# Four-image-pair attention at the end of a fused block: values transposed two steps later, and six column products regrouped

## The chip, the cores and the metric

The kernel runs on one core of one Trainium2 chip. The metric is the device time of one execution in microseconds (us), the median of several runs. The profile is one further execution, recorded instruction by instruction.

## The reference

One residual chain of four layers works on x of shape (16, 64, 16, 16) in float32: a dynamic convolution with channel and spatial gates, a linear-attention layer with a pyramid, a masked 3x3 convolution, and an area attention. Each is `x = x + layer(group_norm(x))`. The change touches only the last one:

```
qk = bn(w_qk @ x);  vv = bn(w_v @ x)                 # 1x1 convolutions
pp = bn(depthwise_conv5x5(vv, w_pe))                 # positions
# each image's 256 tokens in 4 areas of 64, 8 heads of 8 channels
attn = softmax(q^T k / sqrt(8))                      # per area and head, 64 x 64
o = attn @ v
y = bn(w_proj @ (o + pp))
```

## The kernel before, in words

Two images lie on the 128 partitions as one *tile* t (0 to 7), and two tiles form a *pair* j (0 to 3, `CH` is 4). The last layer is a loop written out over `NT` = 32 *steps* w, eight for each pair; r8 is w modulo 8, r is w modulo 4. The eight steps of a pair are called a round here, counted from 0: round 1 is steps 8 to 15. Each engine has its own copy of the loop, in its own program order, and the engines meet in semaphores. No scheduler moves anything.

One step handles one eighth of a pair's scores. Its chain goes through three engines:

- TensorE (PE): `scores3(t)` makes the scores of four steps at once, in a burst of 32 matrix passes (L771) into four PSUM banks, at every fourth step.
- VectorE (DVE): `softmax_max(w)` (L1262), then `softmax_in(w)` (L1269) subtracts the maximum and frees the scores' bank. The next burst waits for all four banks.
- ScalarE (ACT): `exp3(w)` (L1562).
- PE: `probs_T(w)` transposes the exponentials (L781), two steps later in its order. All but two of them go to a single PSUM bank, ring "T".
- ACT: `probs_out(w)` (L1568) copies the result out, which frees bank T. ACT's order in step w is `probs_out(w - 2)`, then `exp3(w)`, then what else the step holds.
- PE: `values3(w)` multiplies by the values (L799), four steps later than the score's own step.

After four steps a tile's sum is complete. DVE's `normalise` (L1279, L1281) divides it, PE's `back3` (L810) transposes it, DVE's `add_pos` (L1293) adds the positions, PE's `out3` (L816) projects, DVE's `add_out3` (L1301) adds the residual and the result is stored. `back3`, `out3`, the keys and queries of the next pair, and the values' transposes all share one PSUM bank, ring "M": each waits until the one ahead was read.

Two more streams run in each round for a pair:

- The values of the next pair are computed at r8 = 2. GpSimd (POOL) flattens them (L1683), `block3_v` on PE transposes them (four passes, L743), and ACT's `values_in` writes them out in four copies (L1549). The first `values3` of a pair, four steps into its round, is the first reader.
- The 5x5 depthwise convolution of the positions is split: PE takes the upper rows (L753), POOL the lowest row (L1695, L1700), and DVE one column, as eight *column taps* for a pair (four rows dy, two tiles q; L1256). `positions(j)` (L1242) must come before them, at step 8(j+1)+1. `add_pos` of tile 2j is at step 8(j+1)+6 and that of tile 2j+1 at 8(j+1)+10.

Of the kernel before, what the change touches and what calls it, by code (L numbers as in the profile page):

```python
# [22 lines left out]
W = 16  # L23
HW = W * W
CH = NP // 2
# [7 lines left out]
NT = NP * AREA  # L33
# [38 lines left out]
def columns(j):  # L72

    return 4 if j + 1 < CH else 5


def level_step(jj, s):
# [15 lines left out]
def pos_step(j):  # L93

    return 4 if j + 1 < CH else 2
# [40 lines left out]
def program(nc, x_in, const_in, weight_in, param_in, out):  # L136
    F32 = mybir.dt.float32
    ALU = mybir.AluOpType
# [9 lines left out]
    with ExitStack() as ctx:  # L148
        def sb(name, cols, dt=F32):
            return ctx.enter_context(nc.sbuf_tensor(name, [P, cols], dt))[:, :]  # L150
# [6 lines left out]
        def bank(n, a=0, b=512):  # L157
            return psum[:, n * 512 + a:n * 512 + b]
# [23 lines left out]
        v_pad = sb("v_pad", NP * 400).rearrange("p (t y x) -> p t y x", t=NP, y=20)  # L182
# [27 lines left out]
        pe_w, pe4_w = sm(25), sm(10)  # L210
# [75 lines left out]
        def values_of(t):  # L286
# [5 lines left out]
        acc, opp, yout = (xn_pad.rearrange("p t y x -> p (t y x)")[:, a * HW:b * HW].rearrange("p (s n) -> p s n", n=HW)  # L292
                          for a, b in ((0, 4), (4, 6), (6, 10)))
# [68 lines left out]
        def _(pe):  # L362
# [373 lines left out]
            def block3_v(j, kind):  # L736

                pe.wait_ge(flat_ready, j + 1)
                n = claim(pe, ("va", j), va_ready, 4 * (j + 1), kind)
                for q in range(2):  # L740
                    for a2 in range(2):
                        at = (2 * q + a2) * 128
                        last = tr(bank(n, at, at + 128), v_flat[:, q, a2 * 128:a2 * 128 + 128], ident)  # L743
                last.then_inc(va_mm, 1)
# [14 lines left out]
            def scores3(t):  # L759

                j = t // 2
                if t % 2 == 0:
                    pe.wait_ge(q3_ready, j + 1)
                    pe.wait_ge(km_ready, HG * (j + 1))
                banks = [claim(pe, ("s", 4 * t + r), ssub_ready, 4 * t + r + 1, "S") for r in range(4)]
                for a2 in range(2):
                    for c in range(2):
                        a = 4 * (t % 2) + 2 * a2 + c
                        for r in range(4):
                            rows = slice(32 * r, 32 * r + 32)  # L770
                            last = mm(bank(banks[r], a2 * 256, a2 * 256 + 256)[64 * c:64 * c + 64, :],  # L771
                                      q3[rows, j % 2, a, :], km[rows, j % 2, a, :, :].rearrange("p h m -> p (h m)"),
                                      start=True, stop=True, tile_position=(32 * r, 64 * c))
                            if a2 == 1 and c == 1:
                                last.then_inc(s_mm, 1)
# [59 lines left out]
            for w in range(NT):  # L835
                t, r = divmod(w, 4)
                j, r8 = divmod(w, 8)
                if r == 0 and t >= 1:
                    scores3(t)
                if w >= 2:  # L840
                    probs_T(w - 2)
                if w == 3:
                    group_means(3, 1, "o")
                if w >= 4:
                    values3(w - 4)
                if r == 1 and t >= 3:
                    back3(t - 3)
                if r == 3 and t >= 3:
                    out3(t - 3)
                if j + 1 < CH and r8 == 2:  # L850
                    keys_values3(j + 1, "pos")
                if j + 1 < CH and r8 == 4:
                    queries3(j + 1)
                if r8 == 6 and j + 1 < CH:
                    block3_v(j + 1, "M")
                if 0 <= r8 - pos_step(j) < columns(j):
                    block3_pos(j, r8 - pos_step(j))
            probs_T(NT - 2)
# [14 lines left out]
        def _(dve):  # L873
            v = nc.vector
# [367 lines left out]
                v.tensor_tensor(acc[:, s:s + 2, :].rearrange("p s n -> p (s n)"), bank(where[("pe", j)]),  # L1242
                                low[:, 2 * j:2 * j + 2, :].rearrange("p t n -> p (t n)"), ALU.add).then_inc(acc_ready, 1)

            def column_tap(j, dy):

                if dy == 0:
                    dve.wait_ge(diag_ready, 1)
                for q in range(2):
                    t = 2 * j + q  # L1250
                    if dy == 0:
                        dve.wait_ge(acc_ready, j + 1)
                    else:
                        dve.wait_ge(acc_step, 8 * j + 2 * (dy - 1) + q + 1)
                    a = acc[:, t % 4, :].rearrange("p (y x) -> p y x", y=W)
                    v.scalar_tensor_tensor(out=a, in0=v_pad[:, t, dy:dy + W, 4:4 + W], scalar=pe_w[:, 5 * dy + 4:5 * dy + 5],  # L1256
                                           in1=a, op0=ALU.mult, op1=ALU.add).then_inc(acc_step, 1)

            def softmax_max(w):
                dve.wait_ge(s_mm, w + 1)  # L1260
# [24 lines left out]
            def add_pos(t):  # L1285
                dve.wait_ge(oT_mm, t + 1)
                if t // 2 + 1 < CH:
                    dve.wait_ge(acc_step, 8 * (t // 2) + 6 + t % 2 + 1)
                else:
                    dve.wait_ge(acc_ready, CH)  # L1290
                if t >= 2:
                    dve.wait_ge(y3out_mm, t - 1)
                v.scalar_tensor_tensor(out=opp[:, t % 2, :], in0=bank(where[("oT", t)], 0, HW), scalar=bn_t[:, BNPE:BNPE + 1],  # L1293
                                       in1=acc[:, t % 4, :], op0=ALU.add, op1=ALU.add).then_inc(opp_ready, 1)
# [18 lines left out]
            for w in range(NT):  # L1313
                t, r = divmod(w, 4)
                if r == 0 and t >= 2:
                    normalise(t - 2)
                if r == 0 and t >= 4:
                    add_out3(t - 4)
                if r == 2 and t >= 3:
                    add_pos(t - 3)  # L1320
                softmax_max(w)
                if w >= 9 and w % 8 == 1:
                    positions(w // 8 - 1)
                softmax_in(w)
                if w >= 10 and 2 <= w % 8 < 6:
                    column_tap(w // 8 - 1, w % 8 - 2)
                if w == 1:
                    stats3(1, 1)
                if w == 2:
                    gn_variance(3, 1)  # L1330
                if w == 3:
                    gn_coefs(3, 1)
                if w in (4, 5, 6, 7):
                    gn_apply(3, w, xn3[:, w, :])
# [13 lines left out]
        def _(act):  # L1348
            a = nc.scalar
# [182 lines left out]
            def block3_v(j):  # L1532
                act.wait_ge(kv3_mm, j + 1)
                a.activation(v_pad[:, 2 * j:2 * j + 2, 2:18, 2:18],
                             bank(where[("v3", j)]).rearrange("p (t y x) -> p t y x", t=2, y=W), ACT.Identity,
                             scale=bn_s[:, BNV:BNV + 1], bias=bn_t[:, BNV:BNV + 1]).then_inc(v3_ready, 1)

            def values_in(j, c):

                act.wait_ge(va_mm, j + 1)  # L1540
                if j == 0:
                    act.wait_ge(values_filled, 6)
                    act.wait_ge(zero3_ready, 4)
                src = bank(where[("va", j)])[64 * c:64 * c + 64, :].rearrange("p (a g h d) -> p a g h d", a=4, g=8, h=2)
                at = 8 * (j % 2)
                for hh in range(2):
                    own = va_half[j // 2][64 * hh:64 * hh + 64, at + c:at + 8:2, :, :, :]
                    dst = own.rearrange("p t b (g h) e -> p t (b g) h e", h=2)
                    a.activation(dst[:, :, :, hh, 0:8], src[:, :, :, hh, :], ACT.Copy).then_inc(va_ready, 1)  # L1549
# [14 lines left out]
            def probs_out(u):  # L1564
                act.wait_ge(e3T_mm, u + 1)
                if u >= NE:
                    act.wait_ge(o_mm, u - NE + 1)
                a.activation(e3T[:, u % NE, :], bank(where[("e3T", u)]), ACT.Copy).then_inc(e3T_ready, 1)  # L1568
# [13 lines left out]
            for w in range(NT + 2):  # L1582
                j, r8 = divmod(w, 8)
                if w >= 2:
                    probs_out(w - 2)
                if w < NT:
                    exp3(w)
                if w < 2:
                    values_in(0, w)
                if j + 1 < CH:  # L1590
                    if r8 == 2:
                        block3_k(j + 1)
                        block3_v(j + 1)
                    if r8 == 4:
                        block3_q(j + 1)
                    for h in {3: (0, 1), 4: (2,), 5: (3,)}.get(r8, ()):
                        masked_keys(j + 1, h)
                    if r8 == 6:
                        values_in(j + 1, 0)
                        values_in(j + 1, 1)  # L1600


        @block.gpsimd
# [305 lines left out]
```

## Time and profile before

| What | Value |
|---|---|
| median of 3 runs (lowest to highest) | 253.86 us (253.28 to 254.6) |
| the profiled execution's own time | 252.46 us |
| its span in the trace | 250.3 us |
| PE matrix passes busy | 215.2 us, 86% of the span |
| DVE busy | 173.9 us, 69% |
| ACT busy | 141.9 us, 57% |
| POOL busy | 88.6 us, 35% |

The span is what the trace covers; the execution's own time is 2.16 us longer. A busy share is a mean over layers that have different limits. The attention loop begins with the burst of scores at 152.94 us; what matters for the change lies between 172 and 245 us.

### The profile page before, as it was taken

The page shows a single profiled execution, that of the slowest core. Times are in us where ns is not written, and L with a number is a line of the kernel's source. Part 1 is how long each engine was busy: PE and PEld are TensorE (multiplying, and loading weights), DVE is VectorE, ACT ScalarE, POOL GpSimd, SP SyncE. Part 2 cuts the span into 40 slices and gives each one's busy share as a digit, 9 for nine tenths or more (in the row PEclk, how much of TensorE's full clock was granted, in tenths as well). Part 3 has the DMA queues.
Part 4 walks back from the last instruction along what each step waited for, and adds up shares of the span by engine and source line. Part 5 has one row for each costly group of instructions (what it writes and reads, how often), then busy time and mean ns, then how long its engine had stood idle before and what let it go on. Part 6 is the DMA issues. An engine that isn't in the chain of part 4 may idle for free. (4 is left out here: it accounts for less than half of the span.)

```text
span 250.3 us, 6507 instructions
## 1 busy us (share of the span) xinstructions
PE 215.2 (86%) x2518; PEld 143.5 (57%) x2518; DVE 173.9 (69%) x483; ACT 141.9 (57%) x352; POOL 88.6 (35%) x94
## 2 busy tenths in 40 slices
PE   7889798858799879988978998489989899899993
PEld 6655664537674656678857754345654455465471
DVE  3564543467887596097888667567699599879952
ACT  8324288833385489789730213958586577744530
POOL 7441000000111133011010118099959919998000
PEclk9997999997999999999999999769999999999996
DMA  6930000000000000000000004555025204620002
GB/s 170 409 137 3 1 3 1 3 0 0 3 0 0 1 3 0 0 4 3 3 1 3 3 3 108 128 119 124 0 58 130 56 3 94 144 67 3 24 22 63
DMA packets 6190, 11.84 MB, mean 47 GB/s; under 512 B 1552, under 2 KB 3728, under 8 KB 5904
## 3 DMA queue, kind: packets, MB, share of 16 engines
q1 hardware_dynamic: 5888, 11.17, 16.4%
q8 instruction: 20, 0.33, 0.6%
q10 hardware_dynamic: 272, 0.26, 0.3%
q14 instruction: 10, 0.08, 0.1%
HBM read 4.48 MB, written 1.05 MB: 22 GB/s over the span
## 5 line engine op out<-in xcount | busy, mean ns | idle before, releaser
L1627 POOL TENSOR_TENSOR small<-small 128x4 f32<-128x4 f32 x8 | 8.2, 1021 | 95.9 <-DVE small L911 95.9
L1695 POOL TENSOR_SCALAR region<-v_pad,small 128x512 f32<-128x512 f32 x20 | 32.2, 1617 | 0.0
L1562 ACT ACTIVATE region<-region 128x512 f32<-128x512 f32 x32 | 20.1, 629 | 13.6 <-DVE region L1269 13.6
L1262 DVE TENSOR_REDUCE smax<-psum 128x8 f32<-128x512 f32 x32 | 21.8, 682 | 7.9 <-PE psum L771 7.9
L1568 ACT ACTIVATE region<-psum 128x512 f32<-128x512 f32 x32 | 19.0, 593 | 13.8 <-PE psum L781 13.7
L781 PEld LDWEIGHTS psum<-const,region 128*128 128x128 f32 x128 | 14.1, 145 | 19.3 <-issue 13.1
L781 PE MATMUL psum<-const,region 128*128 128x128 f32 x128 | 21.6, 293 | 1.8 <-ACT region L1562 1.0
L1269 DVE TENSOR_TENSOR region<-psum,smax 128x512 f32<-128x512 f32 x32 | 22.1, 691 | 1.0
L799 PEld LDWEIGHTS psum<-region 128*64 128x64 f32 x512 | 17.6, 137 | 6.1 <-issue 6.1
L799 PE MATMUL psum<-region 128*64 128x18 f32 x512 | 20.7, 214 | 0.4 <-DVE region L1281 0.4
L1700 POOL TENSOR_TENSOR region<-region 128x512 f32<-128x512 f32 x16 | 20.4, 1277 | 1.3
L753 PE MATMUL psum<-region,w 128*32 128x512 f32 x136 | 18.6, 617 | 0.0
L705 PE MATMUL psum<-xn_pad,weight 64*64 64x256 f32 x288 | 17.8, 379 | 0.0
L1416 ACT ACTIVATE X<-psum,small 128x256 f32<-128x256 f32 x8 | 3.4, 471 | 22.4 <-PE psum L705 22.4
L1445 ACT ACTIVATE region<-psum 128x512 f32<-128x512 f32 x20 | 11.0, 626 | 7.2 <-PE psum L546 7.2
L1256 DVE SCALAR_TENSOR_TENSOR xn_pad<-v_pad,small,xn_pad 128x256 f32<-128x256 f32 x24 | 15.0, 665 | 0.0
L892 DVE BATCH_NORM_STATS2 small<-X 128x6 f32<-128x256 f32 x32 | 12.2, 418 | 3.6 <-DMA X<-x 3.1
L368 PE MATMUL psum<-zeros 128*128 128x128 f32 x68 | 13.5, 355 | 1.0 <-DVE zeros L931 1.0
L568 PE MATMUL psum<-region,const 128*128 128x512 f32 x32 | 14.3, 598 | 0.0
L705 PEld LDWEIGHTS psum<-xn_pad,weight 64*64 64x64 f32 x288 | 11.8, 132 | 4.1 <-issue 1.1
L771 PE MATMUL psum<-region 32*64 32x256 f32 x256 | 9.9, 418 | 3.6 <-DVE region L1269 2.8
L368 PEld LDWEIGHTS psum<-zeros 128*128 128x128 f32 x68 | 11.6, 255 | 2.2 <-issue 1.1
(181 smaller groups left out, 469.3 us busy)
## 6 DMA issues: line engine op xcount, KB each, us to landing
region<-v_pad SPq DMA_DIRECT2D x64, 90.0 KB, 2.2
weight<-weight_in SPq DMA_DIRECT2D x1, 1504.0 KB, 11.7
const<-const_in SPq DMA_DIRECT2D x1, 1042.0 KB, 8.6
out<-xn_pad SPq DMA_DIRECT2D x16, 64.0 KB, 2.0
X<-x SPq DMA_DIRECT2D x3, 256.0 KB, 6.3
weight<-weight_in SPq DMA_DIRECT2D x1, 694.0 KB, 6.1
X<-x ACTq DMA_DIRECT2D x1, 256.0 KB, 3.7
const<-const_in SPq DMA_DIRECT2D x1, 64.0 KB, 3.5
```

What stands on the lines that cost most here:

```text
L368: mm(bank(n, 256, 384), zeros, zeros, start=True, stop=True)
L705: last = mm(bank(where[("het", j, b)], 0, HW)[C * p:C * p + C, :], hetW[rows, tap, :], xn_pad[rows, 2 * j + p, dy:dy + W, dx:dx + W], star ...
L753: last = mm(bank(n)[32 * c:32 * c + 32, :], w4[:, c % 2, dx, :], v4[:, j % 2, c, :].rearrange("p (t y x) -> p t y x", t=2, y=20)[:, :, 0:W ...
L781: last = tr(bank(n, q * 128, (q + 1) * 128), e3[:, w % NE, q * 128:(q + 1) * 128], ident)
L799: last = mm(dst[half, a2, 1 - b, h:h + 2, :].rearrange("p h e -> p (h e)"), e3T[:, w % NE, at + 64 * c:at + 64 * c + 64], values_of(t)[:, ...
L1256: v.scalar_tensor_tensor(out=a, in0=v_pad[:, t, dy:dy + W, 4:4 + W], scalar=pe_w[:, 5 * dy + 4:5 * dy + 5], in1=a, op0=ALU.mult, op1=ALU.a ...
L1262: v.tensor_reduce(smax[:, w, :], src, X_AXIS, ALU.max).then_inc(smax_ready, 1)
L1269: v.tensor_tensor(s_sub[:, w % NE, :].rearrange("p (h m) -> p h m", h=HEADS), src, smax[:, w, :].unsqueeze(2).broadcast_to([P, HEADS, AP_] ...
L1562: a.activation(e3[:, u % NE, :], s_sub[:, u % NE, :], ACT.Exp, scale=HD ** -0.5).then_inc(e3_ready, 1)
L1568: a.activation(e3T[:, u % NE, :], bank(where[("e3T", u)]), ACT.Copy).then_inc(e3T_ready, 1)
L1695: g_.tensor_scalar(total if i == 0 else part, win, w_i, None, ALU.mult).then_inc(low_product, 1)
L1700: g_.tensor_tensor(total, total, part, ALU.add).then_inc(low_ready, 1)
```

## The change

On PE, `block3_v(j)` leaves the end of step 8j - 2 and stands directly behind the burst `scores3(2j)` of step 8j (for j = 1, 2, 3). On ACT, the four copies `values_in(j, ..)` leave the end of step 8j - 2 and stand in step 8j between `probs_out` and `exp3`. On DVE, the eight taps of pair 0 and of pair 1, before two in each of the steps r8 = 2, 3, 4, 5, become 1, 2, 1, 1 in those steps and three (all of the second tile) in r8 = 7. Those of pair 2 stay, and pair 3 has none. Nothing is added or removed.

```
+def column_steps(j):
+    if j + 2 < CH:
+        return {2: [(0, 0)], 3: [(0, 1), (1, 0)], 4: [(0, 2)], 5: [(0, 3)], 7: [(1, 1), (1, 2), (1, 3)]}
+    return {2 + dy: [(0, dy), (1, dy)] for dy in range(4)}
+
+def column_place(j, q, dy):
+    return [tap for n in sorted(column_steps(j)) for tap in column_steps(j)[n]].index((q, dy))
...
@@ tensor engine's loop
                 if r == 0 and t >= 1:
                     scores3(t)
+                if r8 == 0 and j:
+                    block3_v(j, "M")
                 if w >= 2:
                     probs_T(w - 2)
...
-                if r8 == 6 and j + 1 < CH:
-                    block3_v(j + 1, "M")
...
@@ vector engine's loop
                 softmax_in(w)
-                if w >= 10 and 2 <= w % 8 < 6:
-                    column_tap(w // 8 - 1, w % 8 - 2)
+                if w >= 8:
+                    for q, dy in column_steps(w // 8 - 1).get(w % 8, ()):
+                        column_tap(w // 8 - 1, q, dy)
...
@@ add_pos
-                    dve.wait_ge(acc_step, 8 * (t // 2) + 6 + t % 2 + 1)
+                    dve.wait_ge(acc_step, 8 * (t // 2) + column_place(t // 2, t % 2, 3) + 1)
...
@@ scalar engine's loop
                 if w >= 2:
                     probs_out(w - 2)
+                if w < NT and j and r8 == 0:
+                    values_in(j, 0)
+                    values_in(j, 1)
                 if w < NT:
                     exp3(w)
...
-                    if r8 == 6:
-                        values_in(j + 1, 0)
-                        values_in(j + 1, 1)
```

The line numbers of the changed kernel are 12 higher on PE, 10 higher in DVE's loop and 11 higher on ACT. The orders below show places in the program, without times.

ACT, from step 6 to step 9, before. L1562 is `exp3`, L1568 `probs_out`, L1549 the four copies of `values_in`; the first row is `exp3(6)`:

```order
L1562 ACTIVATE region<-region 128x512
L1549 ACTIVATE region<-psum 64x4x8x8 x4
L1568 ACTIVATE region<-psum 128x512
L1562 ACTIVATE region<-region 128x512
L1568 ACTIVATE region<-psum 128x512
L1562 ACTIVATE region<-region 128x512
L1568 ACTIVATE region<-psum 128x512
L1562 ACTIVATE region<-region 128x512
```

The same place of the changed kernel (L1573 `exp3`, L1579 `probs_out`, L1560 the copies):

```order
L1573 ACTIVATE region<-region 128x512
L1579 ACTIVATE region<-psum 128x512
L1573 ACTIVATE region<-region 128x512
L1579 ACTIVATE region<-psum 128x512
L1560 ACTIVATE region<-psum 64x4x8x8 x4
L1573 ACTIVATE region<-region 128x512
L1579 ACTIVATE region<-psum 128x512
L1573 ACTIVATE region<-region 128x512
```

The copies moved from behind `exp3(6)` to between `probs_out(6)` and `exp3(8)`.

PE, from step 14 to step 17, before. L743 is `block3_v(2)`, L753 the position passes, L816 `out3(0)`, L771 the burst `scores3(4)`, and pairs of L781 and L799 are `probs_T` and `values3`:

```order
L743 MATMUL psum<-const,region 128x128 x4
L753 MATMUL psum<-region,w4 32x512 x4
L781 MATMUL psum<-const,region 128x128 x4
L799 MATMUL psum<-region 64x18 x8
L816 MATMUL psum<-xn_pad,weight 128x256
L753 MATMUL psum<-region,w4 32x512 x4
L771 MATMUL psum<-region 64x256 x16
L781 MATMUL psum<-const,region 128x128 x4
L799 MATMUL psum<-region 64x18 x8
L781 MATMUL psum<-const,region 128x128 x4
```

The same place of the changed kernel (L755 is `block3_v(2)`, L828 `out3(0)`, L783 the burst):

```order
L765 MATMUL psum<-region,w4 32x512 x4
L793 MATMUL psum<-const,region 128x128 x4
L811 MATMUL psum<-region 64x18 x8
L828 MATMUL psum<-xn_pad,weight 128x256
L765 MATMUL psum<-region,w4 32x512 x4
L783 MATMUL psum<-region 64x256 x16
L755 MATMUL psum<-const,region 128x128 x4
L793 MATMUL psum<-const,region 128x128 x4
L811 MATMUL psum<-region 64x18 x8
L793 MATMUL psum<-const,region 128x128 x4
```

The four transposes went from ahead of `out3(0)` to behind the burst; nothing else changed places.

DVE, steps 13 to 16, before. L1256 are the taps of step 13, L1293 is `add_pos(0)`, L1279 and L1281 are `normalise(2)`, L1301 is `add_out3(0)`:

```order
L1256 SCALAR_TENSOR_TENSOR xn_pad<-v_pad,small,xn_pad 128x256 x2
L1293 SCALAR_TENSOR_TENSOR xn_pad<-psum,small,xn_pad 128x256
L1262 TENSOR_REDUCE smax<-psum 128x8
L1269 TENSOR_TENSOR region<-psum,smax 128x512
L1262 TENSOR_REDUCE smax<-psum 128x8
L1269 TENSOR_TENSOR region<-psum,smax 128x512
L1279 RECIPROCAL orec<-psum 128x32
L1281 TENSOR_TENSOR region<-psum,orec 128x256
L1301 SCALAR_TENSOR_TENSOR xn_pad<-psum,small,X 128x256
L1262 TENSOR_REDUCE smax<-psum 128x8
```

The same place of the changed kernel (L1266 the taps, L1303 `add_pos`, L1289, L1291 and L1311 the rest):

```order
L1266 SCALAR_TENSOR_TENSOR xn_pad<-v_pad,small,xn_pad 128x256
L1303 SCALAR_TENSOR_TENSOR xn_pad<-psum,small,xn_pad 128x256
L1272 TENSOR_REDUCE smax<-psum 128x8
L1279 TENSOR_TENSOR region<-psum,smax 128x512
L1272 TENSOR_REDUCE smax<-psum 128x8
L1279 TENSOR_TENSOR region<-psum,smax 128x512
L1266 SCALAR_TENSOR_TENSOR xn_pad<-v_pad,small,xn_pad 128x256 x3
L1289 RECIPROCAL orec<-psum 128x32
L1291 TENSOR_TENSOR region<-psum,orec 128x256
L1311 SCALAR_TENSOR_TENSOR xn_pad<-psum,small,X 128x256
```

One tap is left in step 13, and three stand in step 15 ahead of `normalise(2)` and `add_out3(0)`.

## Rows read from the trace of the kernel before

**Rows 1.** The page's chain that ended last: its shares by engine.
```profile
PE 10%; DVE 1%; issue 1%; ACT 1%; DVEq 0%; ACTq 0%
```

**Rows 2.** Waits of PE, 168 to 238 us: us in total, times, longest.
```profile
PE psum L799 <- DVE region L1281: 0.4, 2, 0.2
```

**Rows 3.** Timeline, PE, steps 9 and 10: start, us, instruction, idle before.
```profile
179.20 0.63 PE L781 MATMUL psum<-const,region 128*128 128x128 f32 x4 [0.20 <-ACT region L1568]
...
180.60 0.63 PE L781 MATMUL psum<-const,region 128*128 128x128 f32 x4 [0.20 <-ACT region L1568]
```

**Rows 4.** Timeline, ACT, steps 8 and 9, then steps 14 and 15.
```profile
178.45 0.60 ACT L1568 ACTIVATE region<-psum 128x512 f32<-128x512 f32 x1 [2.04 <-PE psum L781]
179.34 0.63 ACT L1562 ACTIVATE region<-region 128x512 f32<-128x512 f32 x1 [0.29 <-DVE region L1269]
179.88 0.58 ACT L1568 ACTIVATE region<-psum 128x512 f32<-128x512 f32 x1
...
194.79 1.64 ACT L1549 ACTIVATE region<-psum 64x256 f32<-64x256 f32 x4
196.46 0.60 ACT L1568 ACTIVATE region<-psum 128x512 f32<-128x512 f32 x1
```

**Rows 5.** Timeline, PE, steps 11 to 13.
```profile
183.34 0.65 PE L799 MATMUL psum<-region 128*64 128x18 f32 x16
184.69 1.12 PE L771 MATMUL psum<-region 32*64 32x256 f32 x32 [0.70 <-DVE region L1269]
...
186.57 0.65 PE L799 MATMUL psum<-region 128*64 128x18 f32 x16 [0.18 <-DVE region L1281]
...
190.42 0.44 PE L810 MATMUL psum<-const,region 128*128 128x128 f32 x2
```

**Rows 6.** Timeline, PE, steps 15 and 16.
```profile
195.19 0.65 PE L799 MATMUL psum<-region 128*64 128x18 f32 x16
196.58 0.67 PE L816 MATMUL psum<-xn_pad,weight 128*128 128x256 f32 x2 [0.75 <-ACT region L1549]
...
198.22 1.12 PE L771 MATMUL psum<-region 32*64 32x256 f32 x32
```

**Rows 7.** Timeline, PE, steps 18 to 26.
```profile
202.12 0.62 PE L781 MATMUL psum<-const,region 128*128 128x128 f32 x4
...
205.80 0.67 PE L816 MATMUL psum<-xn_pad,weight 128*128 128x256 f32 x2 [0.29 <-ACT region L1529]
206.59 1.12 PE L771 MATMUL psum<-region 32*64 32x256 f32 x32
...
218.49 0.67 PE L816 MATMUL psum<-xn_pad,weight 128*128 128x256 f32 x2 [0.75 <-ACT region L1549]
...
224.01 0.62 PE L781 MATMUL psum<-const,region 128*128 128x128 f32 x4
```

**Rows 8.** The taps' line alone: ns min/median/max, first and last start us.
```profile
L1256 DVE SCALAR_TENSOR_TENSOR xn_pad<-v_pad,small,xn_pad x24: 471/608/1132, 182.3 to 234.5; 128x256 f32<-128x256 f32 x24
```

**Rows 9.** Timeline, DVE, steps 12 to 16.
```profile
187.67 1.97 DVE L1256 SCALAR_TENSOR_TENSOR xn_pad<-v_pad,small,xn_pad 128x256 f32<-128x256 f32 x2
...
192.43 0.47 DVE L1293 SCALAR_TENSOR_TENSOR xn_pad<-psum,small,xn_pad 128x256 f32<-128x256 f32 x1
...
195.88 0.36 DVE L1279 RECIPROCAL orec<-psum 128x32 f32<-128x32 f32 x1 [0.33 <-PE psum L799]
196.27 0.42 DVE L1281 TENSOR_TENSOR region<-psum,orec 128x256 f32<-128x256 f32 x1
197.29 0.48 DVE L1301 SCALAR_TENSOR_TENSOR xn_pad<-psum,small,X 128x256 f32<-128x256 f32 x1 [0.59 <-PE psum L816]
```

**Rows 10.** The page's groups: POOL's products, mean ns of one.
```profile
L1695 POOL TENSOR_SCALAR region<-v_pad,small 128x512 f32<-128x512 f32 x20 | 32.2, 1617 | 0.0
```

**Rows 11.** Stretch 160 to 165 us: length, busy of each engine, granted clock, DMA.
```profile
160.00:165.00 5.00, 2.94 (x34) 2.19 (x38) 1.84 (x6) 3.55 (x7) 2.56 (x2) 0.51 0.49 114
```

**Rows 12.** Timeline, PE, the burst of step 4 in that stretch.
```profile
163.84 2.01 PE L771 MATMUL psum<-region 32*64 32x256 f32 x32 [2.06 <-DVE region L1269]
```

More of the change, by code:

```diff
@@ L1243, in positions, with column_tap @@
                                 low[:, 2 * j:2 * j + 2, :].rearrange("p t n -> p (t n)"), ALU.add).then_inc(acc_ready, 1)
-            def column_tap(j, dy):
+            def column_tap(j, q, dy):
+                t = 2 * j + q
                 if dy == 0:
                     dve.wait_ge(diag_ready, 1)
[L1249 to L1257, printed above, removed]
+                    dve.wait_ge(acc_ready, j + 1)
+                else:
+                    dve.wait_ge(acc_step, 8 * j + column_place(j, q, dy - 1) + 1)
+                a = acc[:, t % 4, :].rearrange("p (y x) -> p y x", y=W)
+                v.scalar_tensor_tensor(out=a, in0=v_pad[:, t, dy:dy + W, 4:4 + W], scalar=pe_w[:, 5 * dy + 4:5 * dy + 5],
+                                       in1=a, op0=ALU.mult, op1=ALU.add).then_inc(acc_step, 1)
             def softmax_max(w):
```

## The prediction

> **What bounds the kernel now.** I read the chain that ended last, then the waits, then the timeline of the attention loop, engine by engine. The chain is followed back only over the end of the execution, and of what it covers there PE holds 10% of the span and every other engine 1% or less [rows 1]: passes of PE, one behind another. So in the loop a microsecond that PE loses or gains before step 26 reaches the end, unless a wait takes it back. The reader is to look for PE's few holes, and for what ends each.
>
> There are two kinds in the places that the change touches. ACT's copies of the values hold up `out3` in steps 15 and 23, 0.75 us each [rows 6, 7], because `out3` shares bank M with the values' transposes. DVE is late with the scores of step 11, so the burst of step 12 waits 0.70 us [rows 5]. Smaller: `values3` waits for `normalise`, 0.4 us in two times, 0.2 us at most [rows 2]; `out3(1)` waits 0.29 us for the keys and the burst behind it a little [rows 7].
>
> From step 26 on PE has no hole until the tail. `probs_T(24)`, at 224.01 us [rows 7], is the place at which I take the sum.
>
> **The moved values, the cost.** In step 8j PE now issues the transposes behind the burst, then `probs_T`. What PE saves two steps before, it pays here: four transposes are about 0.6 us, so `probs_T(6)` stays where it was. Behind it ACT does `probs_out(6)` at 178.45 as before [rows 4]. Then come the four copies, then `exp3(8)`, then `probs_out(7)`.
>
> - After the start of a `probs_out`, ACT's next instruction can start 0.50 us later (its 0.60 us overlap a little): 178.95.
> - The copies take 1.64 us; from their start to the next start are 1.67 us (194.79 to 196.46) [rows 4]. So `exp3(8)` starts at 180.62, against 179.34.
> - From its start to that of `probs_out(7)` are 0.54 us, which itself takes 0.58 us [rows 4]: done at 181.74. Before it was done at 180.46, and PE's `probs_T(8)` began 0.14 us later, at 180.60 [rows 3]. Bank T has one place, so `probs_T(8)` now waits until 181.88.
>
> The cost is **1.28 us** of PE, at the third `probs_T` behind the burst. It arises three times (j = 1, 2, 3): before nothing covers it, as PE already waits for bank T there, 0.20 us each at 179.20 and 180.60 [rows 3]. The cover that ACT had in step 8j - 2, where it copied beside PE's long position passes, is what the change gives up. Queued behind PE's wait are `values3(6)` and the projections of the next keys, and ACT's own queue is 1.28 us late until it catches up.
>
> **The gains in round 1.** I count by the spacing of starts; the bracketed wait is about 0.07 us less than the spacing lost.
>
> - The burst of step 12 could have begun 0.58 us behind `values3(7)`, at 183.92; it began at 184.69 [rows 5]: 0.77 us of slack. DVE now starts the round 0.6 us earlier, as the burst of step 8 comes before the transposes and not behind them. It also has one tap in step 10, not two, which is 0.4 us more. So its subtraction for step 11 ends about 183.6 and no longer binds. PE arrives 1.28 us late at 185.2 and loses only 0.51.
> - `values3(8)` waited for `normalise(1)`, 0.18 us [rows 5], so 0.25 by spacing. With PE late and DVE two taps ahead this goes.
> - `out3(0)` no longer waits for the copies: 196.58 instead of 195.19 + 0.58 = 195.77 [rows 6]: 0.81 us.
>
> Sum: 0.77 + 0.25 + 0.81 = **1.83 us**.
>
> **The gains in round 2.** The same wait of `out3(2)` at 218.49, 0.81. The second of `values3`'s waits [rows 2], 0.25. `out3(1)` at 205.80 waited 0.29, so 0.36. The burst of step 20 begins 0.79 us behind `out3(1)`, whose passes fill 0.67 [rows 7]: 0.12. Sum **1.54 us**. In round 0 step 7 has no `out3`, so the copies there held up nobody.
>
> **The three taps of step 15 (and 23)** cost nothing if DVE's hole hides them. Before, DVE ended step 15's subtraction at 195.55, waited 0.33 us for `normalise(2)` and 0.59 us for `out3(0)`, and from 197.77 it waited for the burst, whose first bank comes about 1.2 us behind 198.22 [rows 6, 9]. Now DVE is earlier: with two taps fewer in steps 12 and 13, `add_pos(0)` waits for `back3(0)` instead, which begins at 190.42 + 0.51 - 0.25 and takes 0.44 [rows 5], so about 191.1 instead of 192.43 [rows 9]. Step 15's subtraction then ends near 194.2. A tap took between 0.47 and 1.13 us [rows 8]; the pair at 187.67 took 1.97 us [rows 9]. I take 0.8 us, between the median of 0.61 and that pair, since GpSimd works in this stretch: the three end at 196.6. `normalise(2)` and `add_out3(0)` are 0.36 + 0.42 + 0.48 us [rows 9], done at about 197.9.
>
> Who waits for that? `block3_v(2)` stands behind the burst and needs bank M, which `add_out3(0)` frees. The burst starts at 198.22 + 0.51 - 0.25 - 0.81 - 0.6 (the transposes that left step 14) = 197.1 and takes about 1.1 [rows 6]: PE is there at 198.2. The taps are hidden with 0.3 us to spare.
>
> **The sum.** 3 x 1.28 - 1.83 - 1.54 = **+0.47 us** at `probs_T(24)`, and from there unchanged. Hand-offs of under 0.1 us that I left out speak for a little less; I take +0.4. Its bounds: if nothing is won back, +3.8; if the copies cost nothing, -3.4. Against its own time, 252.46, that is 252.9. The runs' median is 253.86, 1.4 us above the profiled execution and higher than it in every run, so I place the forecast on the median: **254.3 us**, no change that can be told. What a measurement of this kernel can tell from no change is about 0.5%, or 1.27 us.
>
> **Rivals.**
>
> *Faster, the copies fall into ACT's hole.* ACT stands idle for 2.04 us before `probs_out(6)` [rows 4]. If its lateness behind the copies were absorbed, by bank T or by queues deeper than I take them, the holes of steps 12, 15, 20 and 23 would be won for nothing: 3.4 us less, 250.9; with half of the cost absorbed, about 252.8. For it: two real waits of 0.75 us go. Against it: ACT runs in order, and the hole lies ahead of `probs_out(6)`, the copies behind it. 0.13, with the half case in it.
>
> *Slower, DVE is late in step 15.* If each of the three taps takes the longest time of a tap, 1.13 us [rows 8], DVE is 1.0 us later than above, and PE waits 0.7 us for bank M in step 16, and again in step 24. The bound is reached from 0.9 us a tap. That is 0.47 + 1.4 = +1.9, so 255.7. 0.13.
>
> *Slower, a tap waits for a whole GpSimd instruction.* GpSimd's products take 1.62 us each [rows 10]. If each of three taps first stood behind one, they would last 3 x (0.47 + 1.62) = 6.3 us, not 2.4, and `block3_v` and the next step's maximum would both be some 3.5 us late, twice: +7, about 261. Against it: the slowest of 24 taps took 1.13 us [rows 8], so none waited that long. 0.02. The Trainium skill's page SBUF — State Buffer, section "SBUF: two separate sides", says that a VectorE operation with two SBUF inputs and a GpSimd operation lock each other out for the whole instruction. By that rule the taps would go as in this rival; the trace agrees with contention, not with its full length.
>
> *Slower, PE's clock falls.* The new hole before `probs_T(8)` is about 1.5 us long. In the stretch from 160 to 165 us, with PE busy 2.94 of 5 us, the granted clock was 0.51, so mostly the 1.2 GHz level [rows 11], and a burst took 2.01 us [rows 12] instead of 1.12 [rows 5]. Once that happens it costs about 0.9 us for a burst and as much for what lies around it: +2.2 in all, 256.1. Against it: one hole between full stretches is less than there, where holes of over 2 us stood. 0.06.
>
> *The gains don't come,* as another reader of bank M or of the scores' banks is late by as much: up to +3.8, 257.7. 0.04.
>
> **How the numbers follow.** The forecast case has 0.62, and reaches from 253.4 to 255.2. Faster by over 0.5%: 0.13, the first rival, less its half case, plus what the forecast case may be off. Slower: 0.13 + 0.02 + 0.06 + 0.04, less the milder ends, plus the forecast case's upper end: 0.23. Within: 0.64. The range from 252.0 to 256.0 holds the forecast case, the half case and most of the late taps and the slow clock.
>
> **What the changed profile would show.** `probs_T(8)`, `probs_T(16)` and `probs_T(24)` behind an ACT wait of 0.9 to 1.5 us, released by `probs_out`; no wait of `out3` for the copies; no wait of the burst of step 12 for DVE; the burst of step 16 near 197.1; the taps of step 15 together near 2.4 us, and the transposes right behind the burst. I am wrong if ACT's copies lie elsewhere than on this path, or if the transposes wait for `add_out3`.

## The result and the profile after

The changed kernel took 257.62 us in the median of 4 runs (256.05 to 261.08); the kernel before, now with 4 runs, 254.23 us (253.28 to 255.19). The ratio is 1.0148, 95% interval 1.0079 to 1.0218: slower, by about 1 to 2%. A second set, beside the experiments, gave 1.0107 (1.0049 to 1.0164). The ratios, here and below, leave out the runs over 1.5% above the fastest of their kernel, while the medians, and the means of the time at the low clock, are over all runs. The profiled execution took 259.09 us and has a span of 257.0 us, against 250.3.

The pages give the granted clock of PE in 40 slices of the span, in tenths (9 is 90% or more). First the kernel before, then the changed one:

```profile
PEclk9997999997999999999999999769999999999996
```

```profile
PEclk9675999999999999999999999859999958998997
```

Counted from 0, the low digits of the changed kernel in the slices 1 to 3, 25, 26 and 39 lie ahead of step 8 or in the tail, and the kernel before has low digits in those parts too. Those in the slices 32, 33 and 36 lie in the attention loop behind the first scores of pair 2 and pair 3, where the kernel before has its clock in full. The loop from the burst of step 8 to the last `probs_T`, before and after (length, busy time and count of PE matrix passes, of weight loads, DVE, ACT, POOL, then granted clock, DMA share and GB/s):

```profile
176.71:240.07 63.36, 59.56 (x851) 34.72 (x848) 55.29 (x97) 40.15 (x71) 45.10 (x34) 1.00 0.24 57
```

```profile
178.21:247.23 69.02, 64.30 (x855) 36.97 (x852) 54.80 (x97) 41.46 (x75) 42.73 (x34) 0.93 0.22 52
```

**Where the loop went.** The timeline of PE after, the places that answer to [rows 3, 5, 6, 7] (start, us, instruction; L783 the burst, L755 the values' transposes, L793 `probs_T`, L822 `back3`, L828 `out3`):

```profile
179.26 0.66 PE L755 MATMUL psum<-const,region 128*128 128x128 f32 x4
179.75 0.60 PE L793 MATMUL psum<-const,region 128*128 128x128 f32 x4
...
181.13 0.63 PE L793 MATMUL psum<-const,region 128*128 128x128 f32 x4 [0.20 <-ACT region L1579]
...
183.96 0.63 PE L793 MATMUL psum<-const,region 128*128 128x128 f32 x4 [1.62 <-ACT region L1579]
...
187.28 1.12 PE L783 MATMUL psum<-region 32*64 32x256 f32 x32
...
197.48 0.70 PE L828 MATMUL psum<-xn_pad,weight 128*128 128x256 f32 x2
...
199.17 1.12 PE L783 MATMUL psum<-region 32*64 32x256 f32 x32
...
203.64 0.41 PE L822 MATMUL psum<-const,region 128*128 128x128 f32 x2 [0.34 <-ACT region L1560]
204.92 0.63 PE L793 MATMUL psum<-const,region 128*128 128x128 f32 x4 [0.87 <-ACT region L1579]
...
210.79 2.01 PE L783 MATMUL psum<-region 32*64 32x256 f32 x32
...
229.63 0.63 PE L793 MATMUL psum<-const,region 128*128 128x128 f32 x4 [0.86 <-ACT region L1579]
```

The queue of ACT behind the burst of step 8, which explains the 1.62 us (it answers to [rows 4]):

```profile
180.39 0.60 ACT L1579 ACTIVATE region<-psum 128x512 f32<-128x512 f32 x1 [2.60 <-PE psum L793]
180.89 1.65 ACT L1560 ACTIVATE region<-psum 64x256 f32<-64x256 f32 x4
182.56 0.63 ACT L1573 ACTIVATE region<-region 128x512 f32<-128x512 f32 x1
183.22 0.60 ACT L1579 ACTIVATE region<-psum 128x512 f32<-128x512 f32 x1
```

ACT is idle for 2.60 us, then copies for 1.65 us while the next exponential, ready, stands behind the copies. Everything on PE behind bank T waits for that. The burst at 210.79 takes 2.01 us, not 1.12. The waits of PE from 174 to 247 us (total, times, longest) hold none of `out3` and none for DVE any more:

```profile
PE psum L793 <- ACT region L1579: 4.0, 6, 1.6
PE psum L822 <- ACT region L1560: 0.7, 2, 0.3
```

The stretches at the lower clock, read in the same way:

```profile
206.00:214.00 8.00, 8.00 (x87) 4.36 (x84) 4.75 (x10) 4.69 (x9) 4.67 (x4) 0.57 0.29 69
230.00:234.00 4.00, 4.00 (x35) 1.87 (x33) 3.94 (x7) 1.13 (x3) 2.94 (x3) 0.57 0.00 0
```

By the granted clock, some 6.8 us of the first were at the 1.2 GHz level and 3.4 us of the second. The clock was in full up to the holes before 204.92 and 229.63 and fell within 1.6 us behind them, with PE at work again.

The 6.7 us between the two profiled spans split, by spacings of the same instruction in both traces, into:

| From, to | Before | After | Difference |
|---|---|---|---|
| start to `probs_T(6)` | 177.76 | 179.75 | +1.99, not of the change: ahead of step 8 there are 20.4 us at the low level, against 13.6 |
| to `probs_T(8)` | 2.84 | 4.21 | +1.37, the first hole |
| to `probs_T(16)` | 21.52 | 20.96 | -0.56 |
| to `probs_T(24)` | 21.89 | 24.71 | +2.82, with 6.8 us at the low level |
| to `out3(4)` | 14.14 | 15.68 | +1.54, with 3.4 us at the low level |
| to the end | 12.15 | 11.69 | -0.46, the tail's clock fell later |

### The profile page after: what moved, and what is told of

Same layout as the page of the kernel before. It is cut to its first block, busy times and chain, and to the rows that moved or that the text cites. A ratio compares the mean times of both kernels' runs of the same rounds, so it can differ in the third digit from the quotient of the medians.

```text
span 257.0 us, 6510 instructions
## 1 busy us (share of the span) xinstructions
PE 218.7 (85%) x2518; PEld 143.4 (56%) x2518; DVE 173.9 (68%) x483; ACT 141.6 (55%) x352; POOL 86.7 (34%) x94
## 3 DMA queue, kind: packets, MB, share of 16 engines
HBM read 4.48 MB, written 1.05 MB: 22 GB/s over the span
## 4 chain that ended last, share of the span: by engine, by line
PE 60%; DVE 18%; ACT 9%; issue 8%; POOL 3%; DMA 1%; ACTq 0%; DVEq 0%; POOLq 0%
PE psum L765 7%; PE psum L793 7%; PE psum L811 6%; PE psum L580 5%; PE psum L717 5%; PE psum L783 4%; PE psum L629 2%; PE psum L828 2%; PE psum L437 2%; PE psum L731 2%; PE psum L476 2%; DVE small L904 2%; ACT region L1560 2%; DVE small L1128 1%; PE psum L742 1%
## 5 line engine op out<-in xcount | busy, mean ns | idle before, releaser
L1579 ACT ACTIVATE region<-psum 128x512 f32<-128x512 f32 x32 | 19.1, 596 | 29.1 <-PE psum L793 29.0
L793 PEld LDWEIGHTS psum<-const,region 128*128 128x128 f32 x128 | 15.0, 151 | 23.7 <-ACT region L1573 13.8
L793 PE MATMUL psum<-const,region 128*128 128x128 f32 x128 | 22.4, 302 | 4.9 <-ACT region L1579 4.0
L1279 DVE TENSOR_TENSOR region<-psum,smax 128x512 f32<-128x512 f32 x32 | 22.1, 691 | 1.0
L811 PEld LDWEIGHTS psum<-region 128*64 128x64 f32 x512 | 18.6, 145 | 6.1 <-issue 6.1
L811 PE MATMUL psum<-region 128*64 128x18 f32 x512 | 21.9, 219 | 0.0
L1573 ACT ACTIVATE region<-region 128x512 f32<-128x512 f32 x32 | 20.0, 626 | 1.5 <-DVE region L1279 1.2
L765 PE MATMUL psum<-region,w 128*32 128x512 f32 x136 | 20.3, 670 | 0.0
L1266 DVE SCALAR_TENSOR_TENSOR xn_pad<-v_pad,small,xn_pad 128x256 f32<-128x256 f32 x24 | 14.1, 606 | 0.1
L380 PE MATMUL psum<-zeros 128*128 128x128 f32 x68 | 12.6, 337 | 1.0 <-DVE zeros L943 1.0
L783 PE MATMUL psum<-region 32*64 32x256 f32 x256 | 9.8, 418 | 2.8 <-DVE region L1279 2.1
L380 PEld LDWEIGHTS psum<-zeros 128*128 128x128 f32 x68 | 10.6, 236 | 2.2 <-issue 1.1
## 6 DMA issues: line engine op xcount, KB each, us to landing
X<-x SPq DMA_DIRECT2D x3, 256.0 KB, 6.3
X<-x ACTq DMA_DIRECT2D x1, 256.0 KB, 3.6
```

The lines of the kernel that those rows point to most:

```text
L380: mm(bank(n, 256, 384), zeros, zeros, start=True, stop=True)
L765: last = mm(bank(n)[32 * c:32 * c + 32, :], w4[:, c % 2, dx, :], v4[:, j % 2, c, :].rearrange("p (t y x) -> p t y x", t=2, y=20)[:, :, 0:W ...
L793: last = tr(bank(n, q * 128, (q + 1) * 128), e3[:, w % NE, q * 128:(q + 1) * 128], ident)
L811: last = mm(dst[half, a2, 1 - b, h:h + 2, :].rearrange("p h e -> p (h e)"), e3T[:, w % NE, at + 64 * c:at + 64 * c + 64], values_of(t)[:, ...
L1279: v.tensor_tensor(s_sub[:, w % NE, :].rearrange("p (h m) -> p h m", h=HEADS), src, smax[:, w, :].unsqueeze(2).broadcast_to([P, HEADS, AP_] ...
L1573: a.activation(e3[:, u % NE, :], s_sub[:, u % NE, :], ACT.Exp, scale=HD ** -0.5).then_inc(e3_ready, 1)
```

## The experiments

The ratios are to the kernel before, measured on the same chip. For each kernel I also give the loop's length in its profile, from the burst of step 8 to the last `probs_T`, and the time at the low clock level in a whole execution, as the mean over all its runs, worked out as 2 x (1 - mean clock) x span. The same two numbers for the kernel before are 63.36 us and 20 to 22 us, the means of its three sets of 23, 33 and 17 runs (single runs 12 to 36).

| Kernel | Ratio, 95% | Loop | Low clock, mean |
|---|---|---|---|
| changed, again | 1.0107 (1.0049 to 1.0164) | 75.13 (first profile 69.02) | 33 us |
| values alone | 1.0270 (1.0229 to 1.0311) | 68.87 | 40 us |
| taps alone | 0.9902 (0.9857 to 0.9946) | 61.65 | 23 us |
| taps alone, again | 0.9942 (0.9889 to 0.9996) | 61.68 | 24 us |
| changed, filled 10/6/6 | 1.0011 (0.9963 to 1.0058) | 65.50 | 22 us |
| changed, filled 6/3/3 | 1.0007 (0.9948 to 1.0066) | 64.34 | 21 us |
| copies first | 0.9971 (0.9935 to 1.0007) | 62.62 | 23 us |
| copies first, taps | 0.9946 (0.9908 to 0.9985) | 63.03 | 21 us |
| taps, 3 spare copies | 0.9904 (0.9869 to 0.9939) | 61.85 | 21 us |
| taps, 5 spare copies | 1.0338 (1.0261 to 1.0415) | 71.38 | 42 us |
| the same, filled | 1.0159 (1.0109 to 1.0208) | 65.36 | 23 us |

**The changed kernel once more.** No edit.

> The changed kernel as it is, beside the others on one chip. Clock theory (the copies open holes of 1.6 and 1.2 us on PE behind the bursts, and PE's granted clock then falls to its lower level for some us): ratio to before 1.008 to 1.02, and in the profile at least one stretch of granted clock near 0.5 between the burst of step 8 and step 28. Chance theory (the loop itself costs +0.5 us, and the rest was low clock ahead of the loop that either kernel can have): ratio 1.000 to 1.004.

1.0107, and its profile has low clock in three places of the loop, one of them behind the first hole, where the first profile had none:

```profile
182.00:190.00 8.00, 8.00 (x97) 4.81 (x96) 4.40 (x9) 5.64 (x10) 4.30 (x4) 0.57 0.27 65
```

This is as the clock theory has it, and it also shows that a given hole is followed by low clock in one execution and not in another. The runs spread accordingly: four lie at 255.9 to 256.0 us, three at 260.5 to 263.5.

**The values' part alone.** The change without its edit in DVE's loop.

> The values' transposes and copies moved as in the change, the column taps as before. Clock theory: the holes are the same, so the ratio lies with the changed kernel's, 1.008 to 1.02, if anything 0.5 us above it, as DVE's late subtraction in step 11 can come back. Tap theory (the three taps of the last step cost the time by holding up add_out3): ratio 1.000 to 1.004, no low clock in the loop.

The time is worse than that of the whole change, by more than I expected: 1.027. The mean at the low level is 40 us, 18 more than before. The tap theory falls. The loop of the profile, with low clock in the same two places as the first profile of the change:

```profile
178.20:247.07 68.87, 64.23 (x854) 36.90 (x851) 55.13 (x97) 41.63 (x75) 43.44 (x34) 0.93 0.22 52
```

PE's waits in it are those of the whole change, 4.0 us for `probs_out` and 0.7 us for the copies, and from `probs_T(8)` to `probs_T(16)` it takes 20.96 us as well. With the values moved, regrouping the taps brought nothing more in this loop.

**The taps' part alone.** `block3_v` and `values_in` at r8 = 6 as before:

```
+                if r8 == 6 and j + 1 < CH:
+                    block3_v(j + 1, "M")
-                if r8 == 0 and j:
-                    block3_v(j, "M")
...
+                    if r8 == 6:
+                        values_in(j + 1, 0)
+                        values_in(j + 1, 1)
```

> The taps regrouped as in the change, the values' transposes and copies as before. Clock theory: no new hole on PE, full clock through the loop; the burst of step 12 waits 0.4 us less, which is 0.3 to 0.6 us in all: ratio 0.997 to 1.000. Tap theory: ratio 1.008 or more.

It is faster than the kernel before, and by more than I expected: 0.9902, again 0.9942. By the medians of its two sets of 12 runs, 253.21 against 253.97 us and 251.74 against 253.25, the gain is smaller, 0.3 and 0.6%. Its loop is 1.7 us shorter than that of the kernel before, and both are at full clock. The loop, and the waits of PE in it:

```profile
177.51:239.16 61.65, 59.36 (x851) 34.68 (x848) 55.58 (x97) 40.05 (x71) 43.16 (x33) 1.00 0.25 59
```

```profile
PE psum L793 <- ACT region L1579: 0.8, 4, 0.2
PE psum L783 <- DVE region L1279: 0.6, 2, 0.3
PE psum L811 <- DVE region L1291: 0.6, 1, 0.6
PE psum L828 <- ACT region L1540: 0.3, 1, 0.3
```

No wait of `out3` for the copies is left, though the copies stand where they stood. The reason is on ACT, in step 14. Before, `exp3(14)` waited for DVE, and the copies behind it began at 194.79 [rows 4]:

```profile
194.26 0.63 ACT L1562 ACTIVATE region<-region 128x512 f32<-128x512 f32 x1 [1.15 <-DVE region L1269]
```

With the taps alone `exp3(14)` does not wait for DVE and the copies end in time:

```profile
193.12 0.62 ACT L1573 ACTIVATE region<-region 128x512 f32<-128x512 f32 x1
193.79 1.67 ACT L1560 ACTIVATE region<-psum 64x256 f32<-64x256 f32 x4
```

So the 0.75 us waits of [rows 6, 7] were DVE's lateness handed on by ACT. One tap fewer in each of the steps 10, 12 and 13 removes them, and the values need not move.

**The holes filled.** Products of zeros into unused columns of bank "o", in step r8 = 2 ahead of `probs_T`:

```
+                if j and r8 == 2:
+                    for _ in range(10 if j == 1 else 6):
+                        mm(bank(2, 384, 512), zeros, zeros, start=True, stop=True)
```

> The changed kernel with products of zeros (unused columns of a PSUM bank, output unchanged) put into the holes ahead of probs_T(8), probs_T(16) and probs_T(24): 10, 6 and 6 of them, about 0.14 us each. Clock theory: PE has work where it waited, the granted clock stays at 1.00 through the loop, and the time falls to +0.2 to +1.0 us over before (ratio 1.001 to 1.004), 2 us or more under the changed kernel. If the waits alone cost the time, not the clock: as the changed kernel or slower by what the products take, ratio 1.01 or more.

1.0011, and the mean at the low level is back at 22 us. The products took longer than I had estimated (20 passes from 182.41 to the next pass at 184.75, so 0.23 us a product), and outlasted the waits: `probs_T(8)` came 3.47 us behind `probs_T(7)`, against 2.83 without them. Its loop was 65.50 us, at full clock. So a second kernel had 6, 3 and 3.

> The changed kernel with fewer products of zeros in the holes (6, 3 and 3, each two passes of 0.117 us), so that they end before the wait does: output unchanged. Clock theory: full clock in the loop most of the time, and no time of their own, so 0.5 to 1.2 us under the kernel with 10, 6 and 6: ratio 0.996 to 1.002. If the clock falls all the same: ratio 1.008 to 1.015.

1.0007, with 0.7 us of waits of `back3` left and none of `probs_T` over 0.2. The whole loop at full clock:

```profile
177.58:241.92 64.34, 62.57 (x878) 37.77 (x875) 54.94 (x97) 41.49 (x75) 41.92 (x33) 1.00 0.24 56
```

```profile
PE psum L793 <- ACT region L1582: 1.0, 5, 0.2
PE psum L822 <- ACT region L1563: 0.7, 2, 0.3
```

Against the changed kernel, the only edit is useless work that lies in PE's idle time, and the loop is 4.7 us shorter than that of the first profile of the changed kernel (69.02). `probs_T(8)` is no earlier for it, 2.83 us behind `probs_T(7)` in both. So what the products took away was the loss by the clock.

**Copies first.** PE transposes the values ahead of the burst, ACT copies them ahead of `probs_out`, and both are gone from r8 = 6. First with the taps as before, then with the taps regrouped:

```
+                if r8 == 0 and j:
+                    block3_v(j, "M")
                 if r == 0 and t >= 1:
                     scores3(t)
...
+                if w < NT and j and r8 == 0:
+                    values_in(j, 0)
+                    values_in(j, 1)
                 if w >= 2:
                     probs_out(w - 2)
```

> Taps as before; in step 8j PE transposes the values ahead of the burst and ACT copies them out ahead of probs_out, in the 2 us in which it waits for PE anyway. Clock theory and bank-T theory: probs_T(8), (16) and (24) do not wait longer than before (0.2 us), no low clock in the loop, and the copies no longer hold up out3: 0 to 1.5 us less than before, ratio 0.994 to 1.000. If moving the values past the burst of the pair cost the time by itself, wherever they stand: ratio 1.008 or more.

0.9971: between no change and a small gain. Moved this way, into ACT's hole, the values cost nothing that can be told. No wait in its loop is for the copies; the longest are for DVE, 0.6 us.

> The same with the taps regrouped as in the change. The three taps of the last step delay add_out3, which frees the bank that the transposes want, and now the burst stands behind them: a wait of 0.5 to 1 us on PE in steps 16 and 24. If so it is 0 to 1.5 us slower than the kernel with the regrouped taps alone (0.990): ratio 0.990 to 0.997.

0.9946, in the profile 1.4 us longer in the loop than the taps alone (63.03 against 61.65). The transposes wait for `add_out3` (L1311) as expected, 0.9 us in two times, and the burst of one step waits 1.2 us for DVE:

```profile
PE psum L783 <- DVE region L1279: 1.2, 1, 1.2
PE psum L793 <- ACT region L1579: 1.0, 4, 0.3
PE psum L755 <- DVE xn_pad L1311: 0.9, 2, 0.7
```

**The hole made by hand.** On the kernel with the taps alone, three spare copies of zeros between `probs_out` and `exp3` of steps 8, 16 and 24:

```
+                if w < NT and j and r8 == 0:
+                    for i in range(3):
+                        n = 280 * (3 * (j - 1) + i)
+                        a.activation(spare[0:64, n:n + 280], zeros[0:64, 0:1].broadcast_to([64, 280]), ACT.Copy)
```

> The kernel with regrouped taps alone (values as before), plus three copies of zeros on ACT (64 x 280, into unused memory) between probs_out and exp3 of steps 8, 16 and 24, about 1.3 us together: added work, output unchanged. Place theory: ACT's lateness there goes onto bank T and PE, 1.0 to 1.3 us each time, less what PE waits win back, 2.5 to 3.8 us in all, and more where the clock falls: ratio 1.005 to 1.02 against 0.990 without them. If ACT's queue absorbs the work, as it is busy 57% of the time: ratio 0.990.

Half of this expectation fell: 0.9904, as without them. The three took 1.07 us, the wait before `probs_T(8)` was 0.77 us, and the loop grew by 0.2 us (61.85), at full clock: PE's later waits for DVE, 1.2 us in all with the taps alone, gave most of it back. Then five copies in place of three, on alternate halves of the partitions:

> As the kernel with three spare copies, but five (64 x 280, about 0.33 us each, 1.65 us, as long as the four copies of the values): added work, output unchanged; values where they were before, taps regrouped. Place theory: bank T makes a hole of about 1.4 us ahead of probs_T(8), (16) and (24), twice that of the three copies (0.77 us), of which the slack takes back 0.6 us each; the loop is 1.5 to 2.5 us longer than with three, and where the granted clock falls in it another 1 to 3 us: ratio 0.998 to 1.012. If work on ACT is absorbed there however long, and what cost the time was the values' dependence (transposes, bank M): ratio 0.990.

1.0338, more than I expected. The five took 2.2 us, longer than the 1.65 us of the four copies of the values that they were to match, and PE waited up to 1.9 us, so the hole is larger than that of the change. Stretches of this kernel; the second has a hole in it, the last two lie behind holes:

```profile
188.00:200.00 12.00, 12.00 (x156) 6.28 (x154) 10.93 (x19) 10.11 (x19) 11.75 (x10) 1.00 0.52 121
200.00:208.00 8.00, 6.00 (x109) 3.90 (x102) 6.34 (x12) 5.45 (x11) 3.71 (x3) 1.00 0.03 7
208.00:215.00 7.00, 7.00 (x68) 3.82 (x62) 3.27 (x8) 3.75 (x7) 4.51 (x4) 0.51 0.33 77
232.00:236.00 4.00, 4.00 (x42) 2.13 (x42) 3.13 (x6) 1.41 (x3) 2.13 (x3) 0.58 0.00 0
```

Full clock while PE was full (188 to 200) and while it had its hole (200 to 208), and then the low level while it was full again (208 to 215). The values' transposes and copies stood at r8 = 6 as before, so their move had no part in it. Last, five products of zeros in each hole:

> The same with five products of zeros (two passes of 0.117 us each, 1.17 us) in each of the holes. Clock theory: no low clock between the burst of step 8 and the last steps, in the profile or in the mean over runs (about 21 us at the low level in all, as before), and 0 to 3 us under the kernel without them. If the clock has nothing to do with the holes: the same time and the same mean as without.

```profile
177.38:242.74 65.36, 63.06 (x881) 37.97 (x878) 54.90 (x97) 45.89 (x86) 42.42 (x33) 1.00 0.24 56
```

The ratio is 1.0159 in place of 1.0338. 71.38 us became 65.36 at full clock, and the mean at the low level went from 42 to 23 us. `probs_T(8)` came 3.1 us behind `probs_T(7)` with the products and without, against 1.4 with the taps alone. What is left over the taps alone, 65.36 - 61.65 = 3.7 us, is ACT's lateness itself.

## Why the prediction was wrong

The time, 257.62 us, lies above the range of 252.0 to 256.0. The sum put the clock at nothing, and the clock made the difference; slower had a chance of 0.23.

**The cost of the moved copies.** I had 1.28 us three times. Measured behind step 8: 4.21 - 2.84 = 1.37 us, of which the time between `exp3(8)` and `probs_out(7)` makes 0.12 more than I took (0.66, not 0.54). Right in place and about right in size. Behind the bursts of steps 16 and 24 the wait came in two parts, of which I had named one: `back3` waits for the copies, 0.34 us, as it shares bank M with the transposes, and `probs_T` for `probs_out`. So the three waits of `probs_T`, which I had put at 0.9 to 1.5 us each, were 1.62, 0.87 and 0.86 us.

**The gains.** Round 1 with its cost was to be 1.28 - 1.83 = -0.55; measured -0.56. Round 2 was to be -0.26; in the kernel with 6, 3 and 3 fillers, at full clock, from `probs_T(16)` at 204.29 to `probs_T(24)` at 225.85 it is 21.56 against 21.89, so -0.33. From the burst of step 8, which is 0.6 us earlier in the round, to `probs_T(24)` I had +0.47 + 0.6 = +1.1; in that kernel 48.27 us against 47.30, so +1.0. The sum over waits was off by 0.1 us or less. The account of the gains had a fault: I booked 0.81 us in each round to the values' move and other gains to the taps, but either edit removes the wait of `out3` alone, and with the values moved the taps add nothing (`probs_T(8)` to `probs_T(16)` takes 20.96 us with and without them). The gains of the two edits do not add up.

**The taps of the last step.** I took 2.4 us for the three. The rows of the changed kernel, steps 15 and 23:

```profile
196.29 2.34 DVE L1266 SCALAR_TENSOR_TENSOR xn_pad<-v_pad,small,xn_pad 128x256 f32<-128x256 f32 x3
...
220.91 2.80 DVE L1266 SCALAR_TENSOR_TENSOR xn_pad<-v_pad,small,xn_pad 128x256 f32<-128x256 f32 x3
...
224.35 0.48 DVE L1311 SCALAR_TENSOR_TENSOR xn_pad<-psum,small,X 128x256 f32<-128x256 f32 x1
```

In step 16 the transposes stand right behind the burst; in step 24 they begin 1.20 us behind the burst's start, not 1.05, as `add_out3` ends only at 224.83. The rival of late taps was small. That of a tap behind a whole GpSimd instruction did not happen three times in a row; the slowest tap now took 1.43 us, against 1.13.

**The step that failed** is the clock. The sum left the loop at full clock, and the rival "PE's clock falls" had 0.06 and +2.2 us, for one fall behind one hole. My argument against it was that one hole between full stretches is less than the holes of over 2 us in the stretch from 160 to 165 us. The runs showed that holes of this size are enough: in the first profile the clock fell twice, behind waits of 0.20, 0.34 and 0.87 us one after another, and each time PE was full behind it. That cost 69.02 - 64.34 = 4.7 us, twice my price. In the second profile it fell three times, and the loop took 75.13 us. The filled kernels show that the clock carries the loss and not the wait: with the holes filled the changed kernel is at 1.0011 and 1.0007, which is the "no change that can be told" that my sum had.

The Trainium skill's page TensorE: Matmul & The Clock Gate, section "Part 1: The HAM clock gate", says that the array's clock is at its low level by default and that activity of the engine lifts it. By that rule added zero products can shorten a kernel. The trace agrees: 64.30 us of PE work in the loop at a mean clock of 0.93 became 62.57 at 1.00, with 12 products more.

**What stays open.** Which hole the clock falls behind. In the first profile the waits of 0.20 and 1.62 us in steps 9 and 10 were followed by full clock, and the shorter ones of steps 17 and 18 by low clock; in the second profile both were followed by low clock. Neither the longest hole nor the sum of the holes tells them apart. Open too is why values alone is at 1.027 and the whole change at 1.011 and 1.015, though waits and loop are the same in the profiles (68.87 and 69.02 us). The ratio of 1.011 rests on the four runs of 255.9 to 256.0 us; the other three, at 260.5 to 263.5, are where all six runs of values alone lie (259.6 to 260.6). So values alone spends more time at the low level, 40 us against 33 in the mean, and the reason is not shown.

## What to carry to other kernels

Price a new wait of TensorE by the clock too: take some of the work behind each hole at half speed as a case with real weight, also where the hole is no longer than 1 to 2 us, and count every place where the hole comes up. When a wait is released by an engine that was itself waiting, follow it one engine further, since the cheaper edit may be there: here six taps moved on DVE did what moving the values was to do, and the kernel with that edit alone (0.990 and 0.994) is faster than the changed kernel and, by a little, than the one before. If a hole can't be avoided, products of zeros in it are worth a try; they recovered the changed kernel from 1.011 to 1.001.

## What the runs showed of the hardware

- PE was full in the loop's stretches at the low level (8.00 of 8.00 us from 206 to 214), and the granted clock was 1.00 in the stretch with the hole (200 to 208 with five spare copies): the clock fell after the hole, when the work was back, not during it.
- The same hole, 1.62 us before `probs_T(8)`, was followed by full clock in one execution and by a granted clock of 0.57 over 8 us in another.
- A copy of 64 x 280 elements on ACT took 0.42 to 0.43 us by itself. Three on the lower partitions took 1.07 us together, as they overlapped; five that alternated between lower and upper half took 2.2 us, one behind the other. No run alternated three or kept five on one half.
- The time of one kernel spreads with its low clock: the kernel before had between 12 and 32 us at the low level in 33 runs of 249.9 to 257.2 us. In its profile it was 18.5 us, 13.6 of them ahead of step 8 of the attention loop and the rest in the tail.
